# Routing minimum, exponentials and top-k one to two half-states later in the tower, GpSimd's gate and combining weights behind a product

**Profile.** How to read it: one execution, slowest core, us unless ns; L and a number is a source line. 1 busy time by engine, 2 the same in 40 slices (tenths; PEclk the granted TensorE clock), 3 DMA queues, 4 the chain that set the end, 5 groups by cost and what they waited for, 6 DMA issues and landing times.

```text
span 1549.3 us, 21811 instructions
## 1 busy us (share of the span) xinstructions
PE 1444.4 (93%) x6451; PEld 728.4 (47%) x6451; DVE 1111.5 (72%) x1220; ACT 1225.9 (79%) x1873; POOL 985.0 (64%) x566
## 2 busy tenths in 40 slices
PE   8788898889877888999999999999999999999997
PEld 5444545545544543444444444444444444444443
DVE  1497999998999967899998555555555555555553
ACT  2787787787774588888888888888888888888885
POOL 1077887787797665766676556655566556656664
PEclk9889999999999999999999999999999999999999
DMA  3022222222132100111110000000000000000000
GB/s 92 21 58 65 50 69 69 51 70 67 50 74 68 39 28 15 41 53 44 55 53 17 8 7 1 0 1 8 1 0 1 7 0 0 0 1 8 0 0 7
DMA packets 39571, 46.34 MB, mean 30 GB/s; under 512 B 5836, under 2 KB 37310, under 8 KB 39486
## 3 DMA queue, kind: packets, MB, share of 16 engines
q1 hardware_dynamic: 39486, 45.30, 11.0%
HBM read 43.57 MB, written 1.71 MB: 29 GB/s over the span
## 4 chain that ended last, share of the span: by engine, by line
PE 50%; POOL 24%; issue 17%; DVE 5%; ACT 3%; DMA 1%; POOLq 0%; SPq 0%; DVEq 0%; ACTq 0%
POOL m_lo L1293 12%; PE ysum L1117 7%; PE ysum L1118 7%; PE ysum L1119 7%; PE pair L1108 7%; PE pair L1110 7%; PE pair L1109 7%; POOL hc L776 7%; PE pair L1503 2%; DVE hs L764 1%; POOL rs L417 1%; POOL dt_q L601 1%; PE ysum L680 1%; POOL yb L637 1%; PE post L787 1%
## 5 line engine op out<-in xcount | busy, mean ns | idle before, releaser
L1293 POOL TENSOR_TENSOR m_lo<-m,m_hi 128x990 f16<-128x990 f32 x288 | 620.6, 2156 | 368.9 <-ACT m_hi L1206 368.0
L1200 ACT ACTIVATE m<-pair,b_T 128x495 f32<-128x495 f32 x768 | 488.6, 674 | 120.3 <-PE pair L1110 119.5
L1206 ACT CAST m_hi<-m 128x990 f16<-128x990 f32 x384 | 387.8, 1010 | 22.2 <-DVE m L1287 21.5
L1287 DVE TENSOR_TENSOR m<-m,pre 128x990 f32<-128x990 f32 x216 | 255.0, 1184 | 175.6 <-ACT m L1200 164.3
L1287 DVE TENSOR_TENSOR m<-m,post 128x990 f32<-128x990 f32 x168 | 198.7, 1185 | 148.7 <-ACT m L1200 148.5
L1117 PE MATMUL ysum<-m_hi,w_all 128*128 128x495 f16 x768 | 287.6, 375 | 9.8 <-POOL m_lo L1293 6.7
L1108 PE MATMUL pair<-x_hi,w_all 128*128 128x495 f16 (+1 forms) x768 | 286.9, 374 | 2.1 <-DVE yb L872 1.4
L1119 PE MATMUL ysum<-m_hi,w_all 128*128 128x495 f16 x768 | 286.9, 374 | 0.0
L1109 PE MATMUL pair<-x_lo,w_all 128*128 128x495 f16 (+1 forms) x768 | 286.7, 373 | 0.0
L1110 PE MATMUL pair<-x_hi,w_all 128*128 128x495 f16 (+1 forms) x768 | 286.6, 373 | 0.0
L1118 PE MATMUL ysum<-m_lo,w_all 128*128 128x495 f16 x768 | 286.5, 373 | 0.0
(11 more groups left out here) (266 smaller groups left out, 1365.8 us busy)
## 6 DMA issues: line engine op xcount, KB each, us to landing
cs<-c_rows SPq DMA_DIRECT2D x128, 185.5 KB, 3.0
stage<-in_L_ffn_w_dram SPq DMA_DIRECT2D x32, 512.0 KB, 3.9
out_dram<-o_rows SPq DMA_DIRECT2D x6, 192.0 KB
rows<-in_x_dram SPq DMA_DIRECT2D x1, 704.0 KB, 8.4
rows<-in_x_dram SPq DMA_DIRECT2D x1, 512.0 KB, 6.7
wrow<-in_L_tok_W_dram SPq DMA_DIRECT2D x1, 320.0 KB, 2.8
out_dram<-o_rows SPq DMA_DIRECT2D x5, 55.5 KB
rows<-in_x_dram SPq DMA_DIRECT2D x1, 256.0 KB, 3.5
```

The lines of the kernel that those rows point to most:

```text
L1200: act.activation(m[j % BUFS][:, h, :], up_bank[j % 2][h][:, 0:WIDE], ACT.Gelu, scale=1 / (XSCALE * WSCALE), bias=b1_T[:, bass.ds(BLOCKS * ...
L1206: act.copy(m_hi[j % BUFS][:], m[j % BUFS][:]).then_inc(hi_ready, 1)
L1287: dve.tensor_tensor(m[j % BUFS][:], m[j % BUFS][:], bank[:, 0:WIDE].unsqueeze(1).broadcast_to([P, HALVES, WIDE]), ALU.mult).then_inc(m_rea ...
L1293: eng.tensor_tensor(m_lo[j % BUFS][:], m[j % BUFS][:], m_hi[j % BUFS][:], ALU.subtract).then_inc(lo_ready[LO_ON[j]], 1)
```

**Timings so far.**

| | before |
|---|---|
| time, median of 3 (lowest, highest) | 1551.13 us (1549.52, 1551.36) |
| the profiled execution, its span | 1551.22 us, 1549.3 us |
| busy over the span | TensorE 93%, VectorE 72%, ScalarE 79%, GpSimd 64% |
| busy in 373 to 435 us (one sequence of the tower) | TensorE 54.8, VectorE 58.8, ScalarE 49.9, GpSimd 51.2 us of 62 |
| busy in 600 to 660 us (experts) | TensorE 58.0, VectorE 50.4, ScalarE 49.1, GpSimd 39.9 us of 60 |

**Reference program.**

```python
h = relu(batchnorm(conv1d(x, W, taps=5) + b))          # x (8, 375, 128) -> h (8, 371, 128)
# selective scan (Mamba), inner width 256, 16 states
xz = layernorm(h) @ in_proj_w.T ; x_in, z = split(xz)
xc = silu(depthwise_conv3(x_in) + conv_b)
delta, B, C = split(xc @ x_proj_w.T) ; delta = softplus(delta @ dt_w.T + dt_b)
hs[t] = exp(delta[t] * A) * hs[t-1] + (delta * xc)[t] * B[t]
y = (sum_over_states(hs * C) + xc * D) * silu(z)
h = h + layernorm(y, ln_g, ln_b) @ out_w.T
# dense evaluation of 64 experts, 42 of them weighted
probs = softmax(layernorm(h) @ router_w + router_b)
top_w = softmax(top_k(probs, 42)) ; comb = scatter(top_w)
out = h + sum_e comb[:, e] * (gelu(xn @ w1[e] + b1[e]) @ w2[e] + b2[e])
```

**Modification.** Only numbers in `WHEN` change. `gate` goes from 4 to 5. `top`, `probs`, `drop1` to `drop3`, `weights` and `cw_high` are put one half-state later, `exp`, `exp_again`, `comb_flip` and `comb_out` two, `cw_low` three. So on VectorE `top` stands behind the product of state 15, `probs` behind the scan of state 15 and `weights` behind the scan of state 1; on GpSimd `gate` and `cw_low` stand behind the product `hc` of their state; on TensorE `comb_flip` stands behind the state sum of state 1; on ScalarE `comb_out` stands in half-state 4 of the sequence after.

```diff
-            "z_in1": 29, "raw3": 31, "silu": 31, "sum_up": 5, "gate": 4, "mean2": 6, "center2": 8, "sq2": 9,
+            "z_in1": 29, "raw3": 31, "silu": 31, "sum_up": 5, "gate": 5, "mean2": 6, "center2": 8, "sq2": 9,
...
-            "norm3": 24, "logits": 26, "x_high": 28, "x_low": 30, "top": 29, "exp": 26, "probs": 30, "exp_again": 27,
-            "drop1": 31, "drop2": 32, "drop3": 33, "weights": 34, "cw_high": 33, "cw_low": 32, "comb_flip": 33, "comb_out": 34,
+            "norm3": 24, "logits": 26, "x_high": 28, "x_low": 30, "top": 30, "exp": 28, "probs": 31, "exp_again": 29,
+            "drop1": 32, "drop2": 33, "drop3": 34, "weights": 35, "cw_high": 34, "cw_low": 35, "comb_flip": 35, "comb_out": 36,
```

**Predicted.** VectorE was taken to set the pace, so waits count: about 2 us for the minimum, 9 to 10 us for center2, zero to 1 us at the tower's end, together +9 to +12 us; forecast 1560 us, range 1547 to 1568 us.

**Effect.** The kernel now needs 2.1% more time.

| | before | after |
|---|---|---|
| median (lowest, highest) | 1551.24 us (1549.52, 1553.08) | 1583.68 us (1581.62, 1584.88) |
| profiled execution: its time, its span | 1551.22, 1549.3 us | 1581.62, 1579.7 us |
| start of the last scan of the tower | 522.0 us | 549.8 us |
| first weighting product of the experts (L1287) | 529.1 us | 559.3 us |

Ratio 1.0209, 95% interval 1.0197 to 1.0222: slower by 32.4 us. The spans differ by 30.4 us, and 30.2 us of that are there when the experts start. All of it arises in the tower.

The account below looks back on a forecast made before the run.

Parts of the forecast that it names:

- VectorE sets the pace: In the tower VectorE was busy 58.8 of 62 us, so whatever makes it wait lengthens the run.
- `top` behind the product wins nothing: On VectorE the product `pair` still waits for its TensorE cast, queued behind the logits; the 1.73 us wait only changes name.
- the dt product comes 2.1 us later: On TensorE flip (0.55 us), `comb_out` (0.47 us) and two evictions (about 1 us) come in series before the second dt product.
- the minimum's own 0.36 us per sequence: On VectorE the minimum now follows the product instead of filling its wait: about 2 us over six sequences.
- 1.9 us per sequence for center2: VectorE waits this long after the later dt product, 0.2 us slack taken off: 9 to 10 us over five sequences.
- keeps its clock: Case for not slower: TensorE's clock holds, waits at sequence starts shorten, 1 us per sequence won, 1544 us; faster 0.20.
- no further wait for sum_up: At the sequence's start on VectorE: no added wait counted; the not-slower case even had its waits shorten (1.73 us once).
- GpSimd's and weights' moves are free: GpSimd stops waiting for the weights but has slack, 51 of 62 us busy; gate and `sum_up` keep their order; no cost.
- Tower's end: The first gelu waits for a later exponential while the last scan is earlier: zero to 1 us more.

**Why the direction was right and the size was wrong.**

**Main cause.** The change made the kernel 32.4 us slower (1551.24 to 1583.68 us). Half of it is caused by the place of the weights' transpose `comb_flip` and of its eviction `comb_out`: with these two steps alone at their new places the kernel took 1567.47 us, 16.3 us more. The transpose now stands in TensorE's queue ahead of the second dt product, and `comb_out` in ScalarE's queue ahead of the two evictions that free the bank for it. So transpose, `comb_out`, two evictions and the dt product follow each other, TensorE idles 1.49 us, and mean2, the mean over the channels for which VectorE's step center2 waits, ends 3 us later behind sum_up (the step that starts this chain) than before.

**Second cause.** The four steps gate, weights, cw_high and cw_low cost some 13.8 us more (with the minimum, exponentials and top-k put back the kernel took 1.0189 times the time of before, against 1.0100 with the transpose and its eviction alone). That size is rough: the intervals are 1.0157 to 1.0221 and 1.0076 to 1.0123. Of it 4.3 us are read directly: the last product of `weights` runs beside a product of GpSimd and takes 1.06 us for 0.36 us. How the rest splits among gate, weights and GpSimd's part was not tried, and its cause stays open.

**What was forecast rightly.** That VectorE sets the pace and that the change turns into its waits: 29.1 us of additional waits against 30.2 us of delay at the start of the experts. That `top` behind the product wins nothing, since the product waits for a cast that is queued behind the logits: in one sequence it now waits 2.27 us where `top` waited 1.73 us, and with minimum, exponentials and top-k alone moved the kernel took 1552.45 us (ratio 1.0007, interval 0.9997 to 1.0017). That the dt product comes 2.1 us later: measured 2.0 us. The waits of minimum and product together grew from 10.8 to 16.0 us; some 3 us of that are in the place of the old waits, mostly the minimum's own 0.36 us per sequence, which the forecast put at about 2 us, and 2.1 us are two new waits of the product in a later state. The forecast's own terms add up to 11 to 13 us and not to the 9 to 12 us that it gives; this slip is small beside the miss.

**Step that failed: 1.9 us per sequence for center2.** The sum added the serial steps at the durations of a busy TensorE and took 0.2 us off as slack, 9 to 10 us over five sequences. Over these five center2 waited 15.0 us (1.5 us before), 3.04 us in two of them, and 2.0 us more in the next sequence, which has no dt product any more. The missing 1.1 us per sequence are the clock: behind the dt product the state sum took 2.58 us for 1.50 us and mean2 1.98 us for 1.52 us, with a granted clock of 0.74 where it had been 1.00; 0.33 us of it was hidden, as mean2 had waited that long for the gate before. In the one of the five sequences where state sum and mean2 took just 1.41 us each, center2 waited 1.56 us, less than the forecast's 1.9 us. The serial steps bring the lower clock by themselves. In the changed kernel with twelve more dummy matmuls ahead of the first dt product the clock was at full up to the 1.49 us gap and 0.70 behind it, and center2 waited 3.04 us still; with the transpose put behind the dt product as well, the gap was gone, the state sums there took 1.41 to 1.42 us and center2 waited 0.47 us. The prediction had called a TensorE that "keeps its clock" a thing of the other side, and had no term for losing it; yet the kernel before already showed the price, a state sum of 2.68 us at a granted clock of 0.66. The dummy matmuls alone took 10.7 us off the changed kernel (1572.99 us), without a change of order.

**Step that failed: no further wait for sum_up.** The forecast had no term for it. Its waits grew from 5.0 to 10.8 us. The transpose used to stand in TensorE's gap ahead of the first dt product. With the transpose and its eviction alone moved, TensorE waited 1.65 to 1.87 us there and sum_up 9.1 us in total. In the changed kernel `weights` also stands ahead of `rest`, which that product needs, and TensorE waited up to 3.1 us there (13.0 us in five waits, 2.4 us in five before). The state sum that sum_up waits for took 2.68 us in four of these five sequences; before, it was that slow in two (2.4 and 2.68 us). Dummy matmuls in this gap brought sum_up to 0.23 us in four sequences.

**Step that failed: GpSimd's and weights' moves are free.** GpSimd's slack was read as an average (51 of 62 us busy). What counted was which instruction is released together with which. The Trainium skill, "SBUF — State Buffer", Who interferes with whom, says that a VectorE instruction with two inputs in SBUF and a GpSimd instruction that reads SBUF lock each other out. By that rule the trace agrees: the product of `weights` (1.06 us for 0.36 us) ends just behind GpSimd's. The gate (GpSimd's product with silu(z), which mean2 needs) lost a little: its product now stands behind `hc` of state 2, which must wait for the same state sum as sum_up, so it started 0.5 us behind sum_up's end (393.73 to 394.23 us). In the changed kernel this was hidden in most sequences, as mean2 came later still; with the transpose behind the dt product and the dummies in, it is what is left: mean2 waits some 0.5 us for the gate and center2 0.47 us.

**Tower's end.** Expected were zero to 1 us; from the last scan to the first product of the experts it was 9.5 us for 7.1 us (549.8 to 559.3, 522.0 to 529.1 us), so 2.4 us. But some 1.3 us of that are the instructions of `probs`, which only moved from ahead of the last scan to behind it. What is new is that the first drop waits 1.02 us for the second exponential: about 1 us, the upper end of what was expected.

**What the repairs leave.** Moving the transpose behind the dt product gave back 9.7 us (1574.02 us), the dummies 10.7 us, both together 14.3 us (1569.40 us): they share part of the gain. That fits the traces, where both take waits for TensorE out of the same stretch. A theory that these two make up all but some 6 us fell: 19.3 us over the kernel before remained. The trace finds about 5 us of them in the product of `weights`, about 4.3 us in the products `pair` (waits of 13.0 us, less the 0.4 us of before and the 8.3 us that `top` no longer has in the tower), and 2.9 us in sequence 1, where the dummies themselves delay sum_up. Some 6 us more stand in waits of center2 (2.0 us over before), of the first drops for the second exponential (2.1 us) and of the step ahead of the reciprocal roots (1.8 us).

**What to carry to other kernels.**

When a step moves in one queue, list what stands behind it in the same half-step on every engine: a transpose or eviction put ahead of a link of another chain makes the two chains serial. Gaps of 1.5 to 3.1 us on TensorE were charged twice here, once as the gap and once in slower matmuls after it; take the price of a stretch at the clock that the rows show after such a gap. And check what a moved step starts together with: behind a scan, VectorE's small product and GpSimd's large one run side by side.

**What was not expected of the hardware.**

- Twelve extra dummy matmuls per sequence made the changed kernel 10.7 us faster; TensorE's granted clock over the run rose from 0.965 to 0.977.
- The lower clock followed short gaps. With the dummies in, it was 1.00 up to a gap of 1.49 us and 0.70 in the 5.6 us behind it. With 2.6 us without a matmul (382.0 to 384.6 us) the next 3.7 us had 0.68, and the 6.4 us after that, though TensorE was busy 6.33 us of them, 0.65. The windows of the second case, with the transpose behind the dt product:

```profile
382.00:384.60 2.60, 0.00 (x0) 0.02 (x1) 2.50 (x7) 0.96 (x3) 1.78 (x2) 1.00 0.00 0
384.60:388.30 3.70, 3.61 (x8) 1.41 (x8) 2.41 (x2) 1.82 (x4) 0.42 (x1) 0.68 0.27 54
388.30:394.70 6.40, 6.33 (x17) 3.64 (x18) 4.53 (x6) 3.84 (x8) 4.50 (x3) 0.65 0.18 32
```

- A VectorE product of 128x192 took 0.36 us alone and 1.06 to 1.47 us beside a product of GpSimd. The kernel before had this price already, in the product of `probs`: 1.73 to 1.88 us in all seven places of the tower, each beside a product of GpSimd, and 0.36 us in the experts, where none ran:

```profile
520.21 1.63 POOL L776 TENSOR_TENSOR hc<-hs,cs 128x742 f32<-128x742 f32 x1 [2.46 <-PE ysum L680]
520.32 1.73 DVE L905 TENSOR_TENSOR qn<-ex,srec 128x192 f32<-128x192 f32 x1
...
590.27 0.36 DVE L905 TENSOR_TENSOR qn<-ex,srec 128x192 f32<-128x192 f32 x1
```
